# Named PSUM banks per step, a new order of tokens in a query tile, and whole arms behind the branch, in an eight-core attention and gate block

### What does this kernel compute?

```python
# x: (2, 1024, 512)
xn = layernorm(x)
# attention: 16 query heads, 4 key/value heads, D = 128, rotary positions
qkv = einsum('bsh,oh->bso', xn, w_qkv)
q, k = layernorm(q) * g + b, layernorm(k) * g + b      # over each head
q, k = rope(q), rope(k)
scores = q @ k.T / sqrt(128), causal
s = (softmax(scores) @ v) @ w_o.T
# feed-forward with integer weights: DIM 512, HID 1408
W = (wq.astype(float32) - 128) * scale[:, None]
g = silu(W_down @ (silu(W_gate @ xn) * (W_up @ xn)))
out = x + s * g
```

### What does the change do?

Each use of PSUM names one of six banks in TensorE's list, and waits for the step that held that bank before. The T and PV steps take part in this. The 128 tokens of a query tile are stored with the unit innermost instead of outermost, so that the split of the attended tile reads and writes packed rows, while the splits of q and of x read or write with a stride of four; the host reorders rows to match. The inverse sums still go through DRAM; the inverse itself is a reciprocal on VectorE instead of a power on GpSimd. The minimum of a score row in two pieces is chained through the second piece's start value, without a step of its own. On TensorE and VectorE the branch encloses all later steps, with the arm for weights without a low part first. The norm gains and shifts come by one load, as do the mask and the three scales, and the sine table is stored once, with its sign put in by the table steps (not shown). The lists of all five engines are written anew; shown are part of TensorE's and part of VectorE's.

```diff
-WORK_RING, T_RING = 3, 2
-WIDE_RING = WORK_RING + T_RING + 1
+BANKS = 6
 X_RING, XT_RING, ROT_RING, TWIST_RING = 3, 3, 3, 2
-H_RING, Q_RING, PT_RING, A_RING, L_RING = 2, 3, 5, 2, 2
+H_RING, Q_RING, PT_RING, A_RING = 2, 3, 5, 2
...
-PE_ORDER = order("""
-xturn0 xturn1 xturn2 K0 K1 V0 xturn3 V1 xturn4 V2 K2 V3 V4 xturn5 turn0 K3 turn1 K4 xturn6 V5 V6 turn2 K5 xturn7 turn3
-K6 turn4 K7 count0 V7 gu0 gu1 gu2 turn5 down0 gu3 gu4 down1 down2 turn6 gu5 turn7 Q0.0 down3 Q0.1 gu6 down4 gu7 down5
-gu8 down6 gu9 down7 gu10 down8 turn8 turn9 down9 down10 S0.0.0 S0.1.0 S0.2.0 S0.3.0 S0.4.0 S0.4.1 S0.5.0 S0.5.1 S0.6.0
-S0.6.1 S0.7.0 S0.7.1 T0.0.0 T0.0.1 Q1.0 T0.0.2 T0.0.3 Q1.1 T0.1.0 T0.1.1 PV0.0.0 PV0.0.1 PV0.0.2 PV0.0.3 T0.1.2 T0.1.3
-PV0.1.0 PV0.1.1 T0.1.4 T0.1.5 PV0.1.2 PV0.1.3 turn10 PV0.1.4 PV0.1.5 T0.1.6 T0.1.7 S1.0.0 S1.1.0 S1.2.0 S1.3.0 PV0.1.6
-PV0.1.7 O0 turn11 O1 S1.4.0 S1.4.1 S1.5.0 T1.0.0 S1.5.1 S1.6.0 T1.0.1 S1.6.1 S1.7.0 S1.7.1 Q2.0 T1.0.2 T1.0.3 Q2.1
-T1.1.0 T1.1.1 PV1.0.0 PV1.0.1 PV1.0.2 PV1.0.3 T1.1.2 T1.1.3 PV1.1.0 PV1.1.1 PV1.1.2 T1.1.4 T1.1.5 PV1.1.3 turn12
...
+def order_in_banks(text):
+
+    words = [word.split("@") for word in text.split()]
+    steps = order(" ".join(word[0] for word in words))
+    return steps, {step: int(word[1]) for step, word in zip(steps, words) if len(word) == 2}
...
+PE_ORDER, BANK = order_in_banks("""
+xturn0@0 xturn1@1 K0@2 xturn2@3 K1@4 K2@5 V0@0 xturn3@1 V1@3 V2@2 xturn4@0 K3@1 V3@4 xturn5@3 V4@5 turn0@2 K4@0 K5@4
+xturn6@3 xturn7@5 V5@1 V6@2 turn1@3 V7@5 K6@1 K7@0 count0@2 turn2@5 branch0 gu0@2 gu1@4 gu2@2 down0 gu3@4 gu4@2 down1
+down2 turn3@3 gu5@4 turn4@2 Q0.0@5 turn5@3 Q0.1@1 down3 down4 gu6@2 gu7@0 turn6@3 gu8@4 down5 down6 gu9@2 gu10@5
+turn7@0 turn8@4 down7 down8 S0.0.0@1 S0.1.0@3 S0.2.0@0 S0.3.0@4 turn9@2 down9 down10 S0.4.0@5 S0.4.1@1 S0.5.0@2
+S0.5.1@3 S0.6.0@0 S0.6.1@4 S0.7.0@5 S0.7.1@1 Q1.0@2 Q1.1@3 T0.0.0@0 T0.0.1@4 T0.0.2@5 PV0.0.0@1 PV0.0.1 T0.0.3@0
+T0.1.0@4 T0.1.1@2 T0.1.2@5 PV0.0.2 PV0.0.3 PV0.1.0@0 PV0.1.1 T0.1.3@4 T0.1.4@2 T0.1.5@5 PV0.1.2 T0.1.6@3 PV0.1.3
+turn10@4 T0.1.7@2 PV0.1.4 PV0.1.5 PV0.1.6 PV0.1.7 O0 S1.0.0@1 O1 turn11@5 S1.1.0@3 S1.2.0@2 S1.3.0@4 S1.4.0@0 S1.4.1@1
+S1.5.0@5 S1.5.1@3 S1.6.0@2 S1.6.1@4 S1.7.0@0 S1.7.1@1 Q2.0@5 T1.0.0@3 T1.0.1@2 T1.0.2@4 Q2.1@0 T1.0.3@1 T1.1.0@3
+PV1.0.0@2 PV1.0.1 T1.1.1@5 PV1.0.2 T1.1.2@4 T1.1.3@1 PV1.0.3 T1.1.4@3 PV1.1.0@5 T1.1.5@4 PV1.1.1 PV1.1.2 T1.1.6@1
...
 """)
 
 ACT_ORDER = order("""
-kvhi0 kvhi1 xhi0 kvhi2 kvhi3 kvhi4 kvhi5 xhi1 xhi2 kvhi6 kvhi7 scan0 scan1 norm0.0 norm0.1 vhi0 norm1.0 norm1.1 xhi3
-scan2 xhi4 scan3 vhi1 scan4 whi0 whi1 whi2 scan5 vhi2 vhi3 scan6 scan7 vhi4 hi0 norm2.0 norm2.1 xhi5 scan8 scan9 hi1
...
 DVE_ORDER = order("""
-xstat0 xstat1 xnorm0 xstat2 kwlo0 xnorm1 xnorm2 kwlo1 kwlo2 kwlo3 xlo0 xstat3 xlo1 xlo2 xnorm3 stat0 stat1 nbias0
-xstat4 xstat5 nbias1 xnorm4 tables0 tables1 tables2 vlo0 xlo3 xlo4 xnorm5 vlo1 rot0 stat2 vlo2 xstat6 nbias2 rot1 vlo3
-xnorm6 stat3 vlo4 xlo5 lo0 nbias3 xstat7 stat4 xlo6 rot2 nbias4 lo1 vlo5 xnorm7 rot3 vlo6 stat5 rot4 lo2 xlo7 nbias5
-stat6 judge0 scale0 stat7 nbias6 wide0 flo0 flo1 flo2 lo3 flo3 flo4 flo5 nbias7 lo4 flo6 rot5 mul0 vlo7 mul1 flo7 flo8
-flo9 tables3 flo10 flo11 flo12 mul2 flo13 flo14 rot6 flo15 rot7 tables4 mul3 lo5 mul4 flo20 flo21 stat8 flo22 flo23
-lo6 mul5 lo7 flo24 nbias8 stat9 flo25 flo26 flo27 tables5 flo28 nbias9 flo29 flo30 mul6 mul7 flo31 rot8 flo32 flo33
-flo34 flo35 mul8 mul9 flo36 rot9 mul10 lo8 lo9 ys0 least0.0.0 ys1 least0.1.0 least0.2.0 least0.3.0 least0.4.0
...
+xstat0 xstat1 xstat2 xnorm0 xnorm1 kwlo0 kwlo1 xlo0 kwlo2 kwlo3 xnorm2 xlo1 stat0 xlo2 xstat3 stat1 nbias0 xstat4
+xstat5 xnorm3 stat2 xnorm4 nbias1 vlo0 xlo3 tables0 tables1 nbias2 vlo1 tables2 xnorm5 vlo2 stat3 xlo4 rot0 xstat6
+xstat7 vlo3 nbias3 xlo5 xnorm6 xnorm7 vlo4 stat4 stat5 scale0 lo0 xlo6 xlo7 rot1 nbias4 nbias5 vlo5 rot2 tables3
+tables4 vlo6 vlo7 stat6 judge0 wide0 tables5 rot3 rot4 fork0 mul0 stat7 mul1 mul2 rot5 lo1 nbias6 nbias7 mul3 mul4 lo2
+lo3 lo4 stat8 nbias8 stat9 lo5 rot6 mul5 mul6 rot7 mul7 nbias9 mul8 rot8 lo6 lo7 lo8 mul9 rot9 mul10 least0.0.0 lo9
+least0.1.0 least0.2.0 least0.3.0 least0.4.0 least0.4.1 least0.5.0 least0.5.1 least0.6.0 least0.6.1 ys0 least0.7.0
+least0.7.1 stat10 stat11 nbias10 tlo0.0.0 tlo0.0.1 linv0 nbias11 linv1 tlo0.0.2 tlo0.0.3 ys1 tlo0.1.0 tlo0.1.1
...
-WORK_KINDS = ("xturn", "K", "V", "Q", "turn", "count", "gu", "S")
-WORK_USES = [step for step in PE_ORDER if step[0] in WORK_KINDS]
-def split_order(steps, kinds):
-
-    at = [n for n, step in enumerate(steps) if step[0] in kinds]
-    return steps[:at[0]], steps[at[0]:at[-1] + 1], steps[at[-1] + 1:]
-
-
-FIRST_SCORES = WORK_USES.index(("S", (0, 0, 0)))
-WORK_BANK = {step: n % WIDE_RING if n < FIRST_SCORES else (n - FIRST_SCORES) % WORK_RING for n, step in enumerate(WORK_USES)}
-
-
-def last_use(bank, uses):
-    return max((n for n, step in enumerate(uses) if WORK_BANK[step] == bank), default=None)
-
-
-WORK_BEFORE = {step: last_use(WORK_BANK[step], WORK_USES[:n]) for n, step in enumerate(WORK_USES)}
-LENT = {bank: last_use(bank, WORK_USES) for bank in range(WORK_RING, WIDE_RING)}
+def until(steps, kind):
+
+    at = [step[0] for step in steps].index(kind)
+    return steps[:at], steps[at + 1:]
+
+
+IN_BANKS = [step for step in PE_ORDER if step in BANK]
+HELD_BEFORE = {step: next((other for other in reversed(IN_BANKS[:n]) if BANK[other] == BANK[step]), None) for n, step in enumerate(IN_BANKS)}
...
-        xq = sb("xq", [P, 2, KC, OWN], F32R)
+        xq = sb("xq", [P, 2, KC, TILES, UQ, QUAD], F32R)
...
-        aT = sb("aT", [P, A_RING, 2, REP, QUAD, UQ], F32R)
-        lrow = sb("lrow", [P, L_RING, QUAD * P])
+        aT = sb("aT", [P, A_RING, 2, REP, UQ, QUAD], F32R)
+        attended = sb("attended", [P, A_RING, REP, UQ, QUAD])
         x_own = sb("x_own", [P, TILES, DIM])
 
-        work = ctx.enter_context(nc.psum_tensor("work", [P, WIDE_RING, DIM], F32))
-        t_ps = work[:, WORK_RING:WORK_RING + T_RING, :]
-        a_ps = work[:, WIDE_RING - 1, :]
+        work = ctx.enter_context(nc.psum_tensor("work", [P, BANKS, DIM], F32))
...
+        def own_part(part):
+            return xq[:, part].rearrange("p c t n u -> p c (t n u)")
+
+        def own_place(n, part):
+            return xq[:, part, :, n // QUAD, :, n % QUAD]
...
-            return src.rearrange("p (h u n) -> p h u n", h=REP, u=QUAD)
+            return src.rearrange("p (h n u) -> p h u n", h=REP, u=QUAD)
...
-        def attended(kq):
-
-            return lrow[:, kq % L_RING, :].rearrange("p (n u) -> p u n", u=QUAD)
-
-        def attended_by_head(kq):
-            return attended(kq).rearrange("p u (h n) -> p h u n", h=REP)
-
-        def wait_work(pe, use):
-
-            if use is None:
+        def packed(ap):
+            return ap.rearrange("p h n u -> p (h n u)")
+
+
+        def wait_bank(pe, step):
+
+            if HELD_BEFORE[step] is None:
                 return
-            kind, a = WORK_USES[use]
+            kind, a = HELD_BEFORE[step]
...
+            if kind == "T":
+                pe.wait_ge(p_low_done, t_index(*a) + 1)
+            if kind == "PV":
+                pe.wait_ge(a_done, a[0] * TILES + a[1] + 1)
...
                     sp.wait_ge(linv_done, kq + 1)
                     sp.dma_start(l_rows[kq].rearrange("(p u) -> p u", u=QUAD),
-                                 linv[:, kq * QUAD:(kq + 1) * QUAD]).then_inc(l_out[kq % L_RING], 16)
+                                  linv[:, kq * QUAD:(kq + 1) * QUAD]).then_inc(l_out[kq % A_RING], 16)
                 if kind == "spread":
                     kq, = a
-                    if kq >= L_RING:
-                        sp.wait_ge(a_low_done, kq - L_RING + 1)
-                    sp.wait_ge(l_out[kq % L_RING], 16 * (kq // L_RING + 1))
-                    sp.dma_start(lrow[:, kq % L_RING, :],
-                                 l_rows[kq].rearrange("(o n) -> o n", o=1).to_broadcast([P, QUAD * P])).then_inc(l_in[kq % L_RING], 16)
+                    if kq >= A_RING:
+                        sp.wait_ge(a_low_done, kq - A_RING + 1)
+                    sp.wait_ge(l_out[kq % A_RING], 16 * (kq // A_RING + 1))
+                    sp.dma_start(packed(attended[:, kq % A_RING]),
+                                  l_rows[kq].rearrange("(o n) -> o n", o=1).to_broadcast([P, QUAD * P])).then_inc(l_in[kq % A_RING], 16)
...
-                if kind == "linv":
-                    kq, = a
-                    at = slice(kq * QUAD, (kq + 1) * QUAD)
-                    pool.wait_ge(exp_done, (kq + 1) * QUAD)
-                    pool.tensor_tensor(linv[:, at], lsum[:, at], minus_one[:, :].to_broadcast([P, QUAD]), ALU.pow).then_inc(linv_done, 1)
                 if kind == "alo":
                     kq, = a
-                    here = aT[:, kq % A_RING]
                     pool.wait_ge(a_high_done, kq + 1)
-                    pool.tensor_tensor(here[:, 1], attended_by_head(kq), here[:, 0], ALU.subtract).then_inc(a_low_done, 1)
```

(115 more changed lines are left out.)

173 lines of the change are left out of this document (88 added, 85 removed).

### What did one profiled run look like?

How to read it: one execution, slowest core, us unless ns; L and a number is a source line. 1 busy time by engine, 2 the same in 40 slices (tenths; PEclk the granted TensorE clock), 3 DMA queues, 4 the chain that set the end, 5 groups by cost and what they waited for, 6 DMA issues and landing times.

```text
span 244.1 us, 3906 instructions; the slowest of 8 cores (235.9 to 244.1 us)
## 1 busy us (share of the span) xinstructions
PE 214.7 (88%) x1158; PEld 180.3 (74%) x1158; DVE 177.4 (73%) x476; ACT 168.6 (69%) x358; POOL 156.6 (64%) x173
## 2 busy tenths in 40 slices
PE   7466999998949959999998899998869999699993
PEld 7344888887839948997887787786658887588882
DVE  2718899999855984547976984888574878995543
ACT  2535998998868927896997744885751788676430
POOL 4336539968496872499847947768693688934230
PEclk9995999999999998999999999999997999999999
DMA  6999999889159660924307500618002531011202
GB/s 151 261 167 336 332 249 307 261 295 257 59 133 355 181 244 7 331 71 145 139 3 208 136 4 0 177 40 195 22 0 55 163 122 53 0 46 45 86 3 86
DMA packets 20760, 34.93 MB, mean 143 GB/s; under 512 B 3584, under 2 KB 4352, under 8 KB 20736
## 3 DMA queue, kind: packets, MB, share of 16 engines
q1 hardware_dynamic: 20736, 34.64, 48.1%
HBM read 34.09 MB, written 0.54 MB: 142 GB/s over the span
## 4 chain that ended last, share of the span: by engine, by line
PE 41%; DVE 18%; DMA 14%; issue 9%; POOL 7%; ACT 5%; SPq 4%; DVEq 0%; ACTq 0%; POOLq 0%
PE work L854 10%; DMA w_raw<-in_wo 7%; PE y_ps L954 6%; PE work L914 6%; PE work L941 6%; DMA xin<-in_x 4%; DVE rot L741 3%; PE work L865 3%; PE y_ps L958 3%; PE work L926 2%; DMA lrow<-l_rows 2%; POOL twist L540 2%; PE work L872 2%; DVE stats L725 2%; ACT pT L652 2%
## 5 line engine op out<-in xcount | busy, mean ns | idle before, releaser
L548 POOL TENSOR_TENSOR w_low<-w_raw,w_high 128x512 fp32r<-128x512 f32 x32 | 42.1, 1337 | 12.8 <-ACT w_high L617 12.8
L854 PE MATMUL work<-kv_high,xT 128*128 128x512 f32 x128 | 36.3, 416 | 4.6 <-DVE xq L714 4.5
L797 DVE TENSOR_TENSOR pT<-work,pT 128x512 fp32r<-128x512 f32 (+3 forms) x48 | 25.4, 553 | 15.3 <-ACT pT L652 15.0
L941 PE MATMUL work<-pT,values 128*128 128x512 f32 (+3 forms) x144 | 31.3, 356 | 4.0 <-DVE lrow L803 3.2
L652 ACT CAST pT<-work 128x512 fp32r<-128x512 f32 (+3 forms) x48 | 21.9, 481 | 15.7 <-PE work L926 15.0
L854 PEld LDWEIGHTS work<-kv_high,xT 128*128 128x128 f32 x128 | 24.2, 197 | 10.3 <-DVE xq L714 5.5
L914 PE MATMUL work<-keys,q 128*128 128x512 f32 (+3 forms) x144 | 29.8, 350 | 0.1
L941 PEld LDWEIGHTS work<-pT,values 128*128 128x128 f32 x144 | 23.4, 189 | 8.3 <-DVE lrow L803 3.9
L645 ACT ACTIVATE pbuf<-pbuf,least 128x128 f32<-128x128 f32 (+7 forms) x32 | 24.8, 780 | 6.7 <-DVE least L792 4.1
L788 DVE CUSTOM_DVE_ANT_0 pbuf<-work,hide 128x512 f32<-128x512 f32 (+3 forms) x48 | 25.0, 551 | 5.4 <-PE work L914 5.2
L594 ACT ACTIVATE rot<-work,nbias,rstd 128x128 f32<-128x128 f32 x64 | 25.1, 471 | 3.2 <-DVE nbias L735 3.1
(11 more groups left out here) (104 smaller groups left out, 470.5 us busy)
## 6 DMA issues: line engine op xcount, KB each, us to landing
w_raw<-in_wq SPq DMA_DIRECT2D x16, 256.0 KB, 4.8
w_raw<-in_wo SPq DMA_DIRECT2D x16, 256.0 KB, 4.5
scan<-in_wg SPq DMA_DIRECT2D x11, 256.0 KB, 5.2
scan<-in_wu SPq DMA_DIRECT2D x11, 256.0 KB, 5.1
scan<-in_wd SPq DMA_DIRECT2D x11, 256.0 KB, 4.9
xin<-in_x SPq DMA_DIRECT2D x8, 256.0 KB, 5.9
kv_raw<-in_wkv SPq DMA_DIRECT2D x8, 256.0 KB, 6.9
lrow<-l_rows SPq DMA_DIRECT2D x8, 256.0 KB, 3.9
```

Source lines behind the costliest of these rows:

```text
L548: pool.tensor_tensor(w_place(i, "low"), w_place(i, "raw"), w_place(i, "high"), ALU.subtract).then_inc(w_low_done, 1)
L797: dve.tensor_tensor(pT[:, n % PT_RING, 1, 0:width], t_ps[:, n % T_RING, 0:width], pT[:, n % PT_RING, 0, 0:width], ALU.subtract).then_inc(p ...
L854: last = pe.matmul(here, xT[:, n % XT_RING, xp, c, :], (kv_high, kv_low)[wp][:, of, c, :], start=c == 0 and xp == wp == 0, stop=c == KC - ...
L941: last = pe.matmul(a_ps[:, QUAD * P - width:], values[:, j, vp, k * D:(k + 1) * D], pT[:, n % PT_RING, pp, 0:width], start=j == 0 and vp = ...
```

### How fast was the old version?

| what | value |
|---|---|
| time, median of 3 runs | 250.36 us (248.63 to 256.85) |
| profiled execution, span | 244.1 us on the slowest core, the cores from 235.9 to 244.1 us |
| TensorE (PE) busy | 214.7 us (88%), 1158 matmuls |
| VectorE (DVE), ScalarE (ACT), GpSimd (POOL) busy | 177.4, 168.6, 156.6 us |
| mean granted TensorE clock, slowest core | 0.972 |
| TensorE's turn steps (L872) waited for VectorE | 2.6 us for rotations, 2.3 us for scores |
| high and low split of q (L605, L748), mean of one | 586 and 688 ns |
| inverse of the sums on GpSimd (L557), mean of one | 1066 ns, 8 times |
| low part of a weight tile, packed (L548), and of an attended tile (L562), mean of one | 1337 and 1554 ns |

### Did it help?

The kernel now needs 6.4% less time.

The changed kernel took 233.89 us (median of 4 runs, 232.66 to 235.50). The ratio to the kernel before is 0.9363, with a 95% interval of 0.9231 to 0.9495: about 16 us off. In some executions of any of these kernels the cores of one die show a lower granted clock than the others and the time is longer; ratios leave such executions out, medians do not. The profiled executions differ by less, 244.1 to 233.7 us of span on the slowest core, because the kernel before scatters (248.6 to 259.9 us in the same comparison) and its profile is of one of its quickest executions.

A forecast was written before the change was run, and what follows sets the result against it. TensorE was taken to bound the kernel where the change acts, busy 214.7 of 244.1 us. Terms 2 + 2 + 2.5 + 2 + 0.5 - 2 = 7 us off 250.4 gave about 243.5, stated as 244; 8 in 10 between 238 and 250.

The forecast's parts named there:

- cheaper steps: Inverse off GpSimd's 1066 ns power, and packed attended tile 0.9 us less per tile, mostly hidden behind TensorE: 0.5 us won.
- the arm that runs comes first: At the branch, where TensorE stands still 3.4 us, the first gate/up step waits for less: 2 us won.
- projection: First query projection waits 2.7 us behind a turn step; own bank and earlier query tables: 2 us won.
- weight times value: It waits 3.2 us for the product with the inverse sums, one bank holding all outputs; rotating banks: 2.5 us won.
- turn steps: In TensorE's waits, turn steps lose another 4.9 us to scores and rotations: 2 us won.
- new front: Three table steps move into a stretch where VectorE is busy 19.64 of 20 us: 2 us of new waits charged.
- The packed attended tile: Split (1126 ns strided) and product (1082 ns) become packed: 0.9 us less per tile with the low part, mostly hidden.
- The split of q: Splits of q, 586 and 688 ns, read PSUM with a stride of four: perhaps 0.5 us dearer on each of eight tiles.

### Why was the prediction wrong in size?

The forecast was 244 us, in a range of 238 to 250, and the kernel took 233.9: faster as said, but by 16 us and not by 7. In what follows, the front is all that comes up to the branch, the heads are all steps from the first score on, and the arms are the two sides of the branch. Built up one part at a time, the medians are these:

| kernel | us | ratio to before |
|---|---|---|
| before | 250 to 259 by series of runs | 1 |
| only cheaper steps and fewer loads | 250.3 | 0.988 (0.970 to 1.006) |
| and new orders and named banks behind the branch, inverse on VectorE | 240.3 | 0.962 (0.952 to 0.972) |
| and the arm that runs put first | 236.2 | 0.950 (0.934 to 0.965) |
| and the new order up to the branch: the changed kernel | 233.9 | 0.936 (0.923 to 0.950) |

Term by term, in us won:

| part | forecast | built up as above | taken out of the changed kernel |
|---|---|---|---|
| the arm that runs comes first | 2 | 4.1 | 8.5 |
| orders and banks behind the branch: projection 2, weight times value 2.5, turn steps 2 | 6.5 | 6.5 to 10.0 | 9.7 (heads only) |
| cheaper steps | 0.5 | 0 to 3, not told from nothing | not run |
| new front | -2 | 2.3 | 2.3 |

**The main cause of the gain is the order of the steps behind the branch with a bank named for each.** It took the kernel from 250.3 to 240.3 us. By the ratios, where each kernel is set against the runs of its own series, that is 2.6 points or some 6.5 us, and the spans of the profiled executions differ by 7.5 us (244.4 and 236.9, means over the cores). Putting the old heads back into the changed kernel cost 9.7 us. So this part was priced about right or somewhat low. Between the kernels of 250.3 and 240.3 us, TensorE lost 3.6 us ahead of the query projections with the old orders and 0.5 with the new ones, 9.2 and 6.2 us ahead of weight times value, and at half clock 8.4 and 6.3 us (means over the cores; lost is what a matmul's start comes later than its quick spacing). Scores gave 2.0 us back, 1.3 to 3.3, since they now wait for the low part of q. Order and banks were always changed together, with the inverse of the sums moving from GpSimd to VectorE, so their shares are not known; that the inverse is 0.9 us shorter can explain at most 1.5 of the 4.3 us that weight times value waited for the product with it.

**The step that failed first is the price of the jump, the second cause of the gain.** I took 2 us for the wait at the branch. With the old arms put back alone, the changed kernel took 242.4 us, 8.5 us more, and 244.0 us with just the two arms swapped. The first gate/up matmul followed the branch by 6.7 and 7.3 us in these, and by 0.26 us in the changed kernel. In each kernel that jumps it starts 1.6 us after a 16 KB packet of instructions has landed, so TensorE waits for instructions. The packet starts 1.1 to 1.2 us after the branch in the kernels with the old front, where no core moved data from 1.5 us before the branch to 1 us behind it, and 4.1 to 4.7 us after it with the new front, where every core moved 147 GB/s or more in that time. That the loads hold the packet back is inferred from this: the two groups do not overlap on any core, but no kernel changed the loads alone. The stop also costs more than its length. In the 15 us from the branch on, the granted clock was half (1.2 GHz) for 8.9 and 10.5 us in the two kernels, and for 0.9 us in the changed one. The Trainium skill, "Runtime: NRT & Kernel Launch", section "Instruction fetch mechanics", says that a taken branch whose target lies outside the sequencer's window "forces a DMA fetch of the target page before execution can continue"; the packets and the constant 1.6 us behind them agree.

**The gains are not a sum.** I added terms read one by one from the waits of the kernel before. The new arms alone on that kernel won nothing (252.5 us, ratio 1.005), though the matmul came 2.9 us sooner after the branch: the first projection then waited 3.7 us for its bank where it had waited 2.7, and K, V and down matmuls lost 2.2 us more. With the new orders behind the branch the same arms won 4.1 us, and with the new front as well 8.5. A wait that is taken away is worth its length only if the next one does not stand ready.

**The second step that failed is the charge for the front, which had the wrong sign.** I charged 2 us since three table steps went into a stretch where VectorE was busy for 19.64 of 20 us. It was busy for 18.36 there afterwards, and with the old front put back the changed kernel took 236.2 us, 2.3 more. That is little above the scatter (235.2 to 238.8 against 232.7 to 235.5 us). It was won only without the jump: with the old arms the kernel took 242.4 us with the new front and 240.3 with the old one, and these runs overlap too. The trace has the reason for a difference, the packet that starts 3 us later behind the new front. My reading after the result, that the front was the gain since 6.1 of 9.7 us vanished from that stage, fell: the stage ends with the branch, and 2.5 of the 6.1 us were the jump's wait. The rest was smaller pieces. With the old front in the changed kernel the stage loses 3.8 us, with the new one 3.2, and 9.3 before.

**What held, and what held by luck.** The projection's bank wait was priced at 2 us and measured 3.1 by the two kernels of 250.3 and 240.3 us; between the kernel before and the changed one it is 2.9. The wait of weight times value for the product with the inverse sums did go, as said: 2.8 us over all cores before, none after. But 2.5 us were not won there. Between the kernel before and the changed one the loss ahead of these steps went from 4.8 to 5.8 us, since they now wait for the low part of the weights; only against the old orders with the cheaper steps, which lose 9.2 us there, are 3.0 us won. Why the same old orders lose 4.8 us in the kernel before and 9.2 with the cheaper steps stays open. That the term looks right in one of the two comparisons is luck in part. The turn steps were priced at 2 us and measured 0.7 by the two kernels and 1.0 between before and changed. The packed attended tile is as cheap as estimated (1126 to 621 ns, 1082 to 689 ns). The split of q, which I had as up to 0.5 us dearer, did not change (592 and 685 ns). The Trainium skill, "SBUF — State Buffer", section "Door 1: The DMA port swizzle", has accesses that each cross to a new 16-byte line of SBUF pay a penalty; the strided rows of SBUF (1126 ns against 621) agree.

### What carries over to other kernels?

Put the arm of a branch that will run first, so that the engine falls into it, and let the jump come where nothing waits for the engine: here that was worth 4 to 8 us of 240 with the new orders, more where the DMA queues were busy, and nothing with the old orders. Name a PSUM bank for each step of a tuned order, and look in the waits for a step that stands for a bank and not for its data. Do not add the waits of one profile up into a gain; undo the parts from the finished kernel as well, since a part that wins nothing alone can be worth 8 us in it.

### What did the runs show of the hardware that was not expected?

- With a jump over the other arm the first matmul came 3.5 to 7.9 us after the branch on every core (0.3 us in the changed kernel, which falls through), and it came 1.6 us after the end of a 16 KB instruction packet in the kernel before and in three versions with the jump.
- That packet started 0.95 to 1.65 us after a branch that jumps on each of 32 cores (four kernels) that moved no data from 1.5 us before the branch to 1 us behind it, and 2.9 to 5.4 us after it on each of 24 cores (three profiled executions) that moved 147 to 384 GB/s in that time.
- ScalarE and VectorE read PSUM with a stride of four fp32 elements at no cost (586 to 592 ns and 688 to 685 ns for 128x512). The product with the inverse sums reads PSUM with a stride of 128 elements in the changed kernel and is still quicker than with its strided rows in SBUF (689 against 1082 ns). The writes of x's own columns to SBUF with a stride of four went from 286 to 412 ns and from 280 to 382 ns (128x128).
- VectorE's reciprocal of 128x4 took 171 ns where GpSimd's power had taken 1066.
